# Weights in front with paired heads, recurrence sums by TensorE, output through head values, right sides in column groups, reads that wait for single stores

## What was changed

Five things are changed. (1) The weight products of layer 0 come before the first normalisation; heads lie in pairs on 128 partitions (64 rows each), ScalarE and VectorE share the copies, and their stores are issued within the normalisation. (2) The output of the cross attention goes from `ot` through the value weights head by head (64 columns each, two heads in the two column halves of TensorE) into `vo`, and then through `wo` by pairs. `psQ` has ten turns per four batches instead of eight. (3) In `layer2_attn` the two sums and the two residual additions are made by TensorE with the identity in PSUM, and copied out by ScalarE. (4) The right sides use four column groups and are stored by four smaller transfers; the landmark marks are computed last instead of first. (5) The picks' rows are spread ahead in four transfers, and each read waits for the stores of its own rows.

```diff
 def context_weights(...)
-                        for h in (2 * j, 2 * j + 1):
-                            mm = pe.matmul(bank[:, h % 2 * C:(h % 2 + 1) * C], wq[:, h], wk[:, h],
-                                           start=True, stop=True)
+                            mm = pe.matmul(psW[:, j % 2, e, a * C:(a + 1) * C], wq[e * DK:(e + 1) * DK, 2 * j + a],
+                                           wk[e * DK:(e + 1) * DK, 2 * j + a], start=True, stop=True)
...
 def context_attention(...)
-                    for half in range(2):
-                        for h in range(H16):
-                            pe.matmul(psQ[:, 0:D], ot[:, half, h].rearrange("p b i -> p (b i)"), w["u"][:, half, h],
-                                      start=(half == 0 and h == 0), stop=False)
+                def head_values(s, j):
+                    for p in range(4):
+                        for half in range(2):
+                            for e in range(2):
+                                h = (j * 4 + p) * 2 + e
+                                mm = pe.matmul(psQ[e * DV:(e + 1) * DV, p * P:(p + 1) * P], wv[:, half, h],
+                                               ot[:, s, half, h].rearrange("p b i -> p (b i)"),
+                                               start=(half == 0), stop=(half == 1))
+                    mm.then_inc(q_in, 1)
...
+                    for p in range(H16 // 2):
+                        pe.matmul(psQ[:, 0:D], vo[:, p], wo[:, p], start=(p == 0), stop=False)
...
+                    v.tensor_copy(vo[:, j * 4:j * 4 + 4].rearrange("p a t -> p (a t)"), psQ[:]).then_inc(q_read, 1)
...
 def layer2_attn(k)
+                    for half in range(2):
+                        way = slice(half * BC, (half + 1) * BC)
+                        pe.matmul(psL[:, half], k.ident[:], low[:, s, way].rearrange(flat), start=True, stop=False)
+                        mm = pe.matmul(psL[:, half], k.ident[:], e2[:, s, way].rearrange(flat), start=False, stop=True)
+                    mm.then_inc(low_ready, 1)
...
+                        pe.matmul(psU[:, half], k.ident[:], past[:, way].rearrange(flat), start=True, stop=False)
+                        mm = pe.matmul(psU[:, half], k.ident[:], e2v[:, way].rearrange(flat), start=False, stop=True)
...
+                    pe.matmul(psO[:], k.ident[:], k.H[:, at], start=True, stop=False)
...
+                    pe.matmul(psO[:], k.ident[:], k.X[:, at], start=True, stop=False)
+                    pe.matmul(psO[:], k.ident[:], k.H[:, at], start=False, stop=True).then_inc(x_summed, 1)
...
+                    act.activation(lows[:, j % 2], low_sum, ACT.Copy).then_inc(low_copied, 1)
+                    act.activation(k.H[:, at], psO[:], ACT.Copy).then_inc(h_stored, 1)
+                    act.activation(k.X[:, at], psO[:], ACT.Copy).then_inc(x_stored, 1)
...
-                    v.tensor_tensor(low[:, s, :, NEXT], low[:, s, :, NEXT], e2[:, s, :, NEXT], ALU.add)\
-                        .then_inc(low_ready, 1)
-                    v.tensor_tensor(top[:, s], past[:], e2v[:], ALU.add).then_inc(top_ready, 1)
-                    v.tensor_tensor(at, at, psO[:, j % 2], ALU.add).then_inc(h_added, 1)
...
 def kernel_matrices(...)
-                                mm = pe.matmul(psR[0:S, half, h % 8 * G * V:(h % 8 + 1) * G * V],
-                                               dist[:, i % 2, h // G, t * G + h % G, :],
+                                mm = pe.matmul(psR[r * S:(r + 1) * S, t % 2, q * G * V:(q + 1) * G * V],
+                                               dist[:, i % 2, r, t * G + q, :],
...
-                        sp.dma_start(r_dram[at:at + 13:4].rearrange("b i c -> i b c"),
-                                     rb[:, t].rearrange("p b h d -> p b (h d)")).then_inc(r_stored[t], 16)
+                        for r in range(G):
+                            sp.dma_start(r_dram[at:at + 13:4, :, r * G * V:(r + 1) * G * V].rearrange("b i c -> i b c"),
+                                         rb[r * S:(r + 1) * S, t].rearrange("p b h d -> p b (h d)"))\
+                                .then_inc(r_stored[t], 16)
...
-                landmarks()
                 right_operand(0)
...
+                landmarks()
 def landmark_solve(...)
-                spread(0)
-                spread(1)
+                sp.wait_ge(hp_ready, TILES)
+                for n in range(4):
+                    sp.dma_start(picks[:, n * 2:n * 2 + 2].rearrange("p n c -> p (n c)"),
...
-                sp.wait_ge(stored, 16 * (B // 8))
 def landmark_read(...)
+                    sp.wait_ge(stored[i], 32)
```

More of the change, by code:

```diff
@@ L1322, in _ @@
                         project(j + 2)
+                    sums(j)
                     if j:
@@ L1385, in _ @@
                 g.memset(past[:, :, 0:1], 0.0).then_inc(firsts_set, 1)
-                g.memset(low[:, :, :, 0:1], 1.0).then_inc(firsts_set, 1)
-                for j in range(CHUNKS):
-                    add(j)
+                g.memset(low[:, :, :, 0:1], 0.0).then_inc(firsts_set, 1)
             @block.vector
@@ L2556, in layer0_attn @@
         kernel_matrices(k, q_dram, k_dram, A, r_dram, marks, RUN, REG, NL)
+        rr = sb("s_rr", [P, S, H16, V])
+        stored = [k.sem(f"s_stored{i}") for i in range(CHUNKS)]
         read = {"w_out": sb("y_w_out", [P, D]),
@@ L2663, in kernel_matrices @@
         temp_ready = k.sem("l_temp_ready")
-        right_done = [k.sem(f"l_right{n}_done") for n in range(2)]
-        right_read = [k.sem(f"l_right{n}_read") for n in range(2)]
+        right_done = k.sem("l_right_done")
+        right_read = k.sem("l_right_read")
         k_stored = [k.sem(f"l_k{n}_stored") for n in range(2)]
@@ L2817, in right_sides @@
                         if i:
[L2819 to L2824, removed]
+                            act.wait_ge(r_stored[t], i * G * 16)
+                        act.wait_ge(right_done, i * TC + t + 1)
+                        act.activation(rb[:, t].rearrange("p b h d -> p h b d"),
+                                       psR[:, t % 2, 0:G * G * V].rearrange("p (h b d) -> p h b d", h=G, b=G),
+                                       ACT.Copy).then_inc(right_read, 1)
                 act.wait_ge(loaded, 112)
@@ L2857, in mask_values @@
                     if i:
-                        for half in range(2):
-                            g.wait_ge(right_done[half], i * TC)
+                        g.wait_ge(right_done, i * TC)
                     for t in range(TC):
@@ L3023, in landmark_solve @@
         plug_stored = k.sem("dp_plug_stored")
-        plug_spread = [k.sem(f"dp_plug{n}_spread") for n in range(2)]
+        plug_spread = [k.sem(f"dp_plug{n}_spread") for n in range(4)]
         squared = k.sem("dp_squared")
@@ L3078, in _ @@
                 sp.wait_ge(solved, 1)
[L3079 to L3084, removed]
-                sp.wait_ge(stored, 16 * (B // 8))
+                for i in range(CHUNKS):
+                    for b in (i * BC, i * BC + 8):
+                        at = home(b)
+                        sp.dma_start(y_dram[b:b + 8], rr[at:at + 29:4].rearrange("p i h d -> p i (h d)"))\
+                            .then_inc(stored[i], 16)
                 for n in range(2):
@@ L3479, in _ @@
-                sp.wait_ge(stored, (BT + 1) * 16)
+                sp.dma_start(wq[:], k.a["L0_xattn_wqT"]).then_inc(q_loaded, 16)
+                sp.dma_start(wk[:], k.a["L0_xattn_wkT"]).then_inc(k_loaded, 16)
+                sp.dma_start(wo[:], k.a["L0_xattn_wo"]).then_inc(o_loaded, 16)
+                sp.dma_start(wv[:], k.a["L0_xattn_wvT"]).then_inc(v_loaded, 16)
+                sp.dma_start(null[:], k.a["L0_xattn_nullT"]).then_inc(rest_loaded, 16)
+                for half in range(2):
+                    sp.dma_start(last[:, half], k.a["ctx_lastT"][half * P:(half + 1) * P, :]).then_inc(rest_loaded, 16)
@@ new lines, in free @@
+                        for e in range(2):
+                            pe.wait_ge(taken[e], j - 1)
+                pe.wait_ge(q_loaded, 16)
+                pe.wait_ge(k_loaded, 16)
+                for j in range(M_STEPS):
+                    free(j)
+                    for a in range(2):
+                        for e in range(2):
+                            mm = pe.matmul(psW[:, j % 2, e, a * C:(a + 1) * C], wq[e * DK:(e + 1) * DK, 2 * j + a],
+                                           wk[e * DK:(e + 1) * DK, 2 * j + a], start=True, stop=True)
+                            if a == 1:
+                                mm.then_inc(filled[e], 1)
@@ new lines, in _ @@
+                pe.wait_ge(o_loaded, 16)
+                pe.wait_ge(v_loaded, 16)
+                for j in range(M_STEPS, W_AT):
+                    half, eight = divmod(j - M_STEPS, 2)
+                    free(j)
+                    for a in range(4):
+                        for e in range(2):
+                            mm = pe.matmul(psW[:, j % 2, e, a * D:(a + 1) * D],
```

(131 more changed lines are left out.)

326 lines of the change are left out of this document (172 added, 154 removed).

## What the kernel has to compute

```python
# layer 0, cross attention: 16 heads of 64, 257 context rows of 256 features and a null key/value
q = split(layernorm(x) @ Wq);  k, v = split(ctx @ Wkv);  k, v = null_kv joined in front
out = layernorm(softmax(q k^T / 8) v @ Wout)

# layer 0, attention: landmark attention, 16 heads of 8
#   a kernel matrix between tokens and landmarks, a regularised solve per head, a read with the result

# layer 2, attention: a recurrence over 32 tokens, forwards and backwards
def step(carry, (kt, vt)):
    a, b, p = carry
    q  = max(p, u + kt); e1, e2 = exp(p - q), exp(u + kt - q)
    out = (e1 * a + e2 * vt) / (e1 * b + e2)
    q2 = max(p + w, kt); f1, f2 = exp(p + w - q2), exp(kt - q2)
    return (f1 * a + f2 * vt, f1 * b + f2, q2), out
x = x + (sigmoid(r) * 0.5 * (wkv_f + wkv_b)) @ Wo.T
```

## The kernel as it stood

| | us |
|---|---|
| median of 3 runs | 4682.25 (4668.89 to 4694.56) |
| profiled execution, its own time | 4693.21 |
| its span in the trace | 4691.4 |
| TensorE, matmuls busy | 3805.9 (81%) |
| VectorE busy | 2774.1 (59%) |
| ScalarE busy | 2084.6 (44%) |
| GpSimd busy | 875.2 (19%) |

### One profiled run, no edit

One profiled execution on the slowest core, in us unless ns is written; L12 is line 12 of the kernel. 1 busy time (PEld: TensorE's weight loads), 2 busy tenths in 40 slices (PEclk: granted clock), 3 DMA queues, 4 the chain that ended last, 5 costly groups with the idle time before them and its releaser, 6 DMA issues. The chain is left out here.

```text
span 4691.4 us, 85272 instructions
## 1 busy us (share of the span) xinstructions
PE 3805.9 (81%) x30810; PEld 2831.4 (60%) x30810; DVE 2774.1 (59%) x5424; ACT 2084.6 (44%) x4510; POOL 875.2 (19%) x840
## 2 busy tenths in 40 slices
PE   7999999999999585279998679899995257869376
PEld 5777878777787354166666356566663135646254
DVE  2555555555555675442223776577777946877783
ACT  2333333333333354544333444378887535654423
POOL 0000000000000131210001036555551022200360
PEclk7999999999999787589998779999997578989667
DMA  3111111111111035220000023222220000000000
GB/s 76 43 55 41 50 46 45 46 45 53 42 50 46 13 113 183 87 100 0 0 0 20 5 114 124 82 72 65 74 65 17 0 5 3 0 13 0 8 2 23
DMA packets 189000, 214.35 MB, mean 46 GB/s; under 512 B 19312, under 2 KB 176976, under 8 KB 181328
## 3 DMA queue, kind: packets, MB, share of 16 engines
q1 hardware_dynamic: 188752, 211.05, 14.4%
HBM read 183.68 MB, written 27.05 MB: 45 GB/s over the span
## 5 line engine op out<-in xcount | busy, mean ns | idle before, releaser
L3758 PE MATMUL c_psO<-c_pt,c_vc 128*128 128x512 f32 x1024 | 482.1, 593 | 2.5 <-ACT c_ot L3845 2.5
L3730 PE MATMUL c_psS<-c_kc,c_qt 128*128 128x257 f32 x2048 | 465.9, 380 | 0.9 <-issue 0.9
L3837 ACT ACTIVATE c_sc<-c_psS,c_mx 128x257 f32<-128x257 f32 x512 | 214.9, 472 | 484.9 <-DVE c_mx L3895 484.9
L3730 PEld LDWEIGHTS c_psS<-c_kc,c_qt 128*128 128x128 f32 x2048 | 381.2, 190 | 66.8 <-issue 17.4
L3884 DVE COPY c_qt<-c_psQ 128x512 f32<-128x512 f32 x248 | 170.5, 687 | 399.9 <-PE c_psQ L3715 399.9
L547 PEld LDWEIGHTS f_psY<-f_w_down,f_hT 128*128 128x128 f32 x2560 | 302.4, 192 | 64.1 <-issue 50.4
L590 ACT ACTIVATE f_hT<-f_psH,f_b_up 128x512 f32<-128x512 f32 x320 | 214.3, 688 | 283.8 <-PE f_psH L537 278.8
L3715 PEld LDWEIGHTS c_psQ<-XT,c_m 128*128 128x128 f32 x1984 | 260.1, 191 | 106.2 <-issue 104.4
L537 PE MATMUL f_psH<-f_xs,f_w_up 128*128 128x512 f32 x640 | 304.6, 612 | 18.3 <-ACT f_hT L590 18.2
L547 PE MATMUL f_psY<-f_w_down,f_hT 128*128 128x128 f32 x2560 | 305.4, 275 | 10.2 <-ACT f_hT L590 7.0
L2223 POOL TENSOR_TENSOR x_sc<-x_sc,x_rec 128x1156 f32<-128x1156 f32 x128 | 270.5, 2113 | 207.4 <-DVE x_rec L2489 207.4
(11 more groups left out here) (794 smaller groups left out, 7675.2 us busy)
## 6 DMA issues: line engine op xcount, KB each, us to landing
c_kc<-in_ctxT SPq DMA_DIRECT2D x128, 257.0 KB, 3.1
c_vc<-in_ctx SPq DMA_DIRECT2D x128, 256.0 KB
g_wide<-g_w_dram SPq DMA_DIRECT2D x32, 1024.0 KB, 8.0
x_kc<-in_ctxT SPq DMA_DIRECT2D x32, 512.0 KB, 4.2
x_vc<-in_ctx SPq DMA_DIRECT2D x64, 256.0 KB
l_k_dram<-l_dist SPq DMA_DIRECT2D x32, 256.0 KB, 3.5
l_q_dram<-l_turn SPq DMA_DIRECT2D x8, 1024.0 KB, 10.0
y_pt<-l_q_dram SPq DMA_DIRECT2D x8, 1024.0 KB, 7.2
```

The costliest lines, as they stand in the source:

```text
L3730: mm = pe.matmul(psS[:, r, 0:KEYS], qt[:, b // BT, half, b % BT, r * G:(r + 1) * G].rearrange("p h i -> p (h i)"), kc[:, b // 2 % 2, b % 2 ...
L3758: mm = pe.matmul(psO[:], vc[:, slot, c % 2, t, half * P:(half + 1) * P], pt[:, c % 2, t], start=(t == 0), stop=(t == 1))
L3837: act.activation(sc[:, b % 2, r, 0:KEYS], psS[:, r, 0:KEYS], ACT.Exp, bias=mx[:, b % 2, r:r + 1]).then_inc(exp_done, 1)
```

## Timing with the edit

Change in run time: -2.8%.

| | before | after |
|---|---|---|
| median, us | 4685.07 | 4556.85 (4551.55 to 4562.11) |
| ratio | | 0.972, 95% interval 0.9706 to 0.9735 |
| profiled execution, its own time / its span, us | 4693.21 / 4691.4 | 4552.12 / 4550.3 |
| mean granted TensorE clock | 0.892 | 0.910 |

The account below looks back on a forecast made before the run. It took TensorE to bound layer 0's cross attention and VectorE layer 2's recurrence, with VectorE the next limit for the right sides. 48 + 25 + 42 + 20 + 22 = 157 us, cut to 145 for new waits: 4537 us, range 4475 to 4610.

Parts of the forecast that it names:

- five terms: Forecast savings by part: output 48, opening 25, layer 0's landmark attention 42, picks with earlier reads 20, layer 2's recurrence 22 us.
- The output through head values: Layer 0's cross attention, bound by TensorE: 64-column pairs at 60 to 65 ns plus 512 full records, about 48 us less.
- The opening: Start of layer 0: paired heads halve the weight and null products, stores hide behind the normalisation, 25 us less.
- The landmark matrices: Layer 0's attention: right sides in four column groups 30 us less, VectorE the next limit; landmarks off the front 12.
- right sides in column groups: Layer 0's attention: could fall by 60 us, but VectorE, busy 15.66 of 20 us, limits it to 30 us less.
- marks off the front: Layer 0's attention: the landmarks, moved off the front, give 12 us.
- The picks and the early reads: Layer 0's picks: part of TensorE's 99.4 us wait is for transfers now made ahead; 20 us less with earlier reads.
- The recurrence: Layer 2, bound by VectorE: two sums and an addition leave it in each of 8 chunks, 22 us less.
- The strongest way to be slower: 64-column pairs do not overlap and small right-side stores cost 50 us: 4723 us; chance of over 0.5% slower 0.03.

## Afterwards

### Why the prediction was right

**The main cause.** The median fell from 4685 to 4557 us because the change takes work off whatever bounds four stages, at no cost to the others: 37.9 us in the opening, 36.5 in the context attention, 34.4 in the landmark attention and 28.7 in the recurrence, 137.5 of 141.1 us between the two profiles (128.2 us between the medians). Putting one part back at a time gave 36.3, 34.6, 32.6 and 27.0 us back in that part's own stage, so the parts add and none is the gain of another. The total came out at 4557 us against 4537 forecast. The engines that bound the stages were named rightly; that the total is this near is in part luck, since of five terms three were too large, by 39 us together, and two too small, by 20.

**The output through head values: 48 us forecast, 36.5 measured.** The rate was right: products with 64 columns, two heads side by side, ran at 125.9 us / 2048 = 61 ns a record, against 60 to 65 forecast, and the 512 full ones took 62.3 us (58 forecast): 45.7 us less than the old products' 233.9. What the sum left out are the neighbours. A context product right behind head values took 1.98 us instead of 1.88; over the stage the context products went from 482.1 to 485.5 us and the transposes from 132.7 to 134.5, and TensorE stood idle 10.6 us instead of 7.9. The timeline of TensorE in the kernel after:

```profile
709.93 1.97 PE L3874 MATMUL c_psQ<-c_ot,c_wv 128*64 128x128 f32 x32
711.83 1.98 PE L3864 MATMUL c_psO<-c_pt,c_vc 128*128 128x512 f32 x4
713.75 1.97 PE L3874 MATMUL c_psQ<-c_ot,c_wv 128*64 128x128 f32 x32
715.64 1.10 PE L3847 MATMUL c_psT<-ident,c_sc 128*128 128x128 f32 x8
716.58 1.88 PE L3864 MATMUL c_psO<-c_pt,c_vc 128*128 128x512 f32 x4
```

The first context and the transpose behind head values are 0.10 and 0.06 us longer than elsewhere (1.88, 1.04). The Trainium skill's page TensorEngine Tiling (Array Packing), section Key Properties, says that a change between tilings of the array drains it; these tenths agree with it. With the old output put back alone, the context products took 482.2 us again, the transposes 132.7, and the stage 1485.0.

**The opening: 25 us forecast, 37.9 measured.** The forecast halved the products for the pairing, at the rate they had. With weights in front but unpaired, the attention still began at 81.5 us, against 87.5 before and 49.6 after: the place is worth 6 us, the pairing, with its layout and shared copies, 32. The step that failed is the rate. Unpaired, 32 records took 13.99 us (437 ns each) behind the normalisation at a granted clock of 0.50, and the same in front, where the profile's clock column said 1.00; that is the 1.2 GHz level in both. Paired, ScalarE's copies of finished banks came 1.70 us apart at first, with twice the heads between them, and 0.86 us apart by the fourth: the level rose to 2.4 GHz inside the first group, and 64 records of the second took 4.1 us instead of 13.9. So pairing gave about twice by itself, and most of twice again by the clock. With the old opening put back alone, unpaired products that began at a granted clock of 1.00 were at 0.50 within 2 us. The weights on 128 partitions also let TensorE begin 4 us earlier. Pairs, layout and shared copies were changed together, so which of them lets the level rise is not shown.

**The landmark matrices: 42 us forecast (30 for right sides in column groups, 12 for marks off the front), 20.7 measured.** The right sides' products did shrink, from 53.9 to 17.0 us, and the loop went from 183.5 to 160.5 us, first product to last copy: 23. It did not give more because TensorE still waited 33.0 us there, 24.7 for ScalarE's copies, while VectorE went from 73% busy (133.5 of 183.2 us) to 83% (136.1 of 163.7). It is the engine nearest to a limit, as forecast; that it sets the pace is not shown, since it still idled 27.6 us. The marks gave 9 us at the front. The step that the forecast left out is the end: from the last right side's copy to the solve's first load it took 11.6 us before and 22.8 after, so 11 us were given back (21.7 to 24.9 in five profiles with the new code, 13.3 with the landmark attention put back). The faster right sides are done before the key stores have landed, so the transfer queue's wait for these, 10.7 us, is no longer hidden behind them, and then it issues 16 small stores in 7.7 us where it was 4 in 2.0. Issuing the matrix copies behind the small stores did not help: 26.9 us, with 15.5 us of issues. The marks, now last, end 9 to 12 us ahead of the load and do not set it. With the same code this stage took 220 to 229 us in five profiles, so 21 to 29 us is the gain.

**The picks and the early reads: 20 us forecast, 13.7 measured.** The picks lost their waits for transfers: first to last product took 42.3 us and now takes 17.6. But the solve's own end, hidden behind them, then set when its result could be stored: the transfer queue waited 11.1 us for it. In the kernel before, the result's stores followed the last row store at once (1969.3 us); after, they begin 11 us behind it:

```profile
1839.24 15.35 SPq L3106 DMA_DIRECT2D dp_rows_dram<-dp_rows  x8
...
1865.70 10.59 SPq L3111 DMA_DIRECT2D l_y_dram<-s_rr  x16
1877.65 5.70 SPq L3328 DMA_DIRECT2D y_yy<-l_y_dram  x12
```

Measured from the solve's first load, the stores begin at 107.1 us instead of 116.5 (9.4 us), the first read's arithmetic follows 14.5 us behind them instead of 17.0 (2.5), and the read is 1.8 us shorter.

**The recurrence: 22 us forecast, 28.7 measured.** The bound was right: VectorE is busy 19.83 of 20 us with the change and 29.83 of 30 with the recurrence put back, and TensorE's identity products kept up. The two sums and the residual addition took 9.4 + 9.7 + 5.5 = 24.6 us of VectorE. The term that was missing is a scan that became shorter without being touched, by 6.4 us in all (below). Together that is 31.0 us, a little more than the stage gave.

**The strongest way to be slower** needed 64-column pairs that do not overlap, and small stores that hold up their stage by 50 us. The pairs overlapped (61 ns against 114 for a full record), and what the stores cost shows at the end of the matrices, where their issue takes 7.7 us instead of 2.0.

### What to carry to other kernels

Price a change stage by stage on what bounds each, and then ask what comes next there: the neighbours on the same engine, the engine that was hidden behind, the transfers still under way when a faster loop ends. Three of five terms were too large for want of that. Products that fill half of TensorE's rows can be worth pairing beyond the factor of two: here the unpaired ones ran at TensorE's lower clock level, or fell to it within 2 us, and the paired ones rose from it. Taking an operation off an engine that is not the bottleneck can still shorten the bottleneck, where the two get in each other's way.

### What the runs showed of the hardware

**A scan of VectorE stretched by an addition of GpSimd.** In the kernel before, one of three scans took longer than its equals (tile view, ns min/median/max):

```profile
L1417 DVE TENSOR_TENSOR_SCAN r_den<-r_f x8: 2282/3358/3362, 3611.0 to 3763.1; 128x1024 f32<-128x1024 f32 x8
```

and in the kernel after, where GpSimd's residual addition is gone:

```profile
L1466 DVE TENSOR_TENSOR_SCAN r_den<-r_f x8: 2283/2284/2285, 3496.7 to 3623.5; 128x1024 f32<-128x1024 f32 x8
```

The timeline of one chunk before shows the two side by side:

```profile
3669.99 1.22 DVE L1413 TENSOR_TENSOR r_f2v<-r_f,r_vv 128x1024 f32<-128x1024 f32 x1
3670.15 2.19 POOL L1380 TENSOR_TENSOR X<-X,H 128x512 f32<-128x512 f32 x1 [21.12 <-DVE H L1472]
...
3671.13 3.36 DVE L1417 TENSOR_TENSOR_SCAN r_den<-r_f 128x1024 f32<-128x1024 f32 x1
...
```

The addition runs from 3670.15 to 3672.34; the scan begins inside it and is 1.08 us longer, about what was left of the addition (1.21). The first two chunks have no addition ahead of the scan and took 2.28 us; the other six took 3.36, about 6.4 us more in all. The addition is stretched too: it took 2.18 to 2.19 us beside VectorE and 1.27 us once, near the end, while VectorE stood idle. With the recurrence put back, the scan's median was 3356 ns again. The Trainium skill's page SBUF — State Buffer, section SBUF: two separate sides, says that VectorE with two SBUF inputs and GpSimd share a pair of ports that one holds for its whole instruction while the other blocks; the scan reads two SBUF inputs, and its 1.08 us agree.

**A clock column that does not tell the level at the start.** In the first 40 us of the kernel with unpaired weights the column shows 1.00 while records of 256 columns follow at 437 ns and those of 128 at 217, as they do at 0.50 in the kernel before. The Trainium skill's page TensorE: Matmul & The Clock Gate, section What's actually happening, names 1.2 GHz as the level from which TensorE starts; the records agree with it, the column does not. Read the spacing of equal records there, not the column.
